# The last expert unit of a fused attention and expert kernel in two parts of 256 tokens, with another order of its neighbours' steps

## The edit

The last unit, (39, 1), is made in two parts of 256 tokens: two products `h_half` into banks of their own, two SiLUs, scalings and splits with signals of their own, and a `y_half` whose 12 matmuls take the two parts in turn, first for output features 0 to 127, then for 128 to 255, with a signal for each. The split of the unit before it, (38, 1), is put ahead of the last unit's SiLU. The eviction of the first 512 tokens (`fin` 0) is put behind the splits of the last unit, and both sets of `rows` behind `y_half`. The eviction of the last 512 tokens is one instruction for the lower features and two of 256 tokens for the upper, all on ScalarE, and the last two `rows` wait for one upper part each.

```diff
--- before.py
+++ after.py
@@ -132,33 +132,36 @@
     order = [(k, t) for k in range(BLOCKS - 2) for t in range(FTILES)]
     order += [(k, t) for t in range(FTILES) for k in range(BLOCKS - 2, BLOCKS)]
     spread = set()
+    ends = *order[-1],
     for n in range(UNITS + LAG):
         s += between.get(n, [])
         if n < UNITS:
             k, t = order[n]
             r = k + 1 - SHARED_BLOCKS
-            s.append(("h", k, t))
-            if n > 0:
+            if n == UNITS - 1:
+                s += [("g", *order[n - 1]), ("h_half", *ends, 0), ("h_half", *ends, 1)]
+            else:
+                s.append(("h", k, t))
+            if 0 < n < UNITS - 1:
                 s.append(("g", *order[n - 1]))
             if 0 <= r < ROUTED_BLOCKS and r not in spread:
                 spread.add(r)
                 s.append(("spread", r))
         if n == UNITS:
-            s.append(("g", *order[n - 1]))
+            s += [("g_half", *ends, 0), ("g_half", *ends, 1), ("fin", 0)]
         if n >= LAG:
             k, t = order[n - LAG]
-            s.append(("y", k, t))
+            s.append(("y_half" if n == UNITS + LAG - 1 else "y", k, t))
             if t == FTILES - 1 and k + SLOTS < BLOCKS:
                 s.append(("w", k + SLOTS))
-            if k == BLOCKS - 1:
-
-                s += [("fin", t)] if t == 0 else [("rows", 0, 0), ("rows", 0, 1), ("fin", t), ("rows", t, 0), ("rows", t, 1)]
+            if n == UNITS + LAG - 1:
+                s += [("fin_lower",), ("fin_upper", 0), ("fin_upper", 1)] + [("rows", i, r) for i in range(FTILES) for r in range(2)]
     return s
 
 
 SCHEDULE = schedule()
 BANKED = {"xt", "kv", "q", "halo", "v2", "s", "pt", "pv", "op", "feat", "logit", "rt", "mix", "sorted",
-          "logits", "turnl", "cwt", "h", "rows"}
+          "logits", "turnl", "cwt", "h", "h_half", "rows"}
 
 WITH_KEYS = {"kv", "halo", "sorted"}
 
@@ -362,6 +365,11 @@
         g_hi = sem("g_hi")
         g_ready = sem("g_ready")
         y_done = sem("y_done")
+        half_scaled = sem("half_scaled")
+        half_hi = sem("half_hi")
+        half_ready = sem("half_ready")
+        y_lower = sem("y_lower")
+        y_upper = sem("y_upper")
         yt_ready = [sem(f"yt_ready{t}") for t in range(FTILES)]
         out_stored = sem("out_stored")
         bank_full = [sem(f"bank_full{k}") for k in range(BANKS)]
@@ -435,6 +443,10 @@
 
         def half(s):
             return slice(s * DH, (s + 1) * DH)
+
+        def g_half(x, s):
+
+            return x[:, UNITS % 2, s * D:(s + 1) * D]
 
         def turned(t2):
 
@@ -839,6 +851,28 @@
                     last = passes(psum("h", k, t), (hi[:, cols], lo[:, cols]), (xhi[:, c], xlo[:, c]), c == 0, c == DC - 1)
                 full(last, "h", k, t)
 
+            def hidden_half(k, t, s):
+                wait_free("h_half", k, t, s)
+                hi, lo = ffn_h[:, k % SLOTS, :], ffn_l[:, k % SLOTS, :]
+                toks = slice(t * FT + s * D, t * FT + (s + 1) * D)
+                for c in range(DC):
+                    cols = slice(c * P, (c + 1) * P)
+                    last = passes(psum("h_half", k, t, s)[:, 0:D], (hi[:, cols], lo[:, cols]), (xh[:, c, toks], xl[:, c, toks]),
+                                  c == 0, c == DC - 1)
+                full(last, "h_half", k, t, s)
+
+            def mixture_half(k, t):
+
+                hi, lo = ffn_h[:, k % SLOTS, :], ffn_l[:, k % SLOTS, :]
+                for m, signal in enumerate((y_lower, y_upper)):
+                    cols = slice(DC * P + m * P, DC * P + (m + 1) * P)
+                    for s in range(2):
+                        if m == 0:
+                            pe.wait_ge(half_ready, s + 1)
+                        last = passes(ps[:, Y_BANK + 2 * t + m, s * D:(s + 1) * D], (hi[:, cols], lo[:, cols]),
+                                      (g_half(gh, s), g_half(gw, s)), False, s == 1)
+                    last.then_inc(signal, 1)
+
             def mixture(k, t):
 
                 n = nth["y", k, t]
@@ -856,12 +890,15 @@
                 for m in range(DC):
                     cols = slice(DC * P + m * P, DC * P + (m + 1) * P)
                     last = passes(ps[:, Y_BANK + 2 * t + m, :], (hi[:, cols], lo[:, cols]),
-                                  (gh[:, n % 2, :], gw[:, n % 2, :]), False, k == BLOCKS - 1)
+                                  (gh[:, n % 2, :], gw[:, n % 2, :]), False, k == BLOCKS - 1 and t == 0)
                 last.then_inc(y_done, 1)
 
             def turn_outputs(t, r):
                 wait_free("rows", t, r)
-                pe.wait_ge(yt_ready[t], DC)
+                if t == 0:
+                    pe.wait_ge(yt_ready[t], DC)
+                else:
+                    pe.wait_ge(yt_ready[t], 2 + r)
                 for j in range(2):
                     at = t * FT + (2 * r + j) * P
                     for m in range(DC):
@@ -872,7 +909,7 @@
             does = dict(
                 warm=warm, xt=xt, kv=keys_values, q=queries, halo=halo, v2=v2_rows, s=scores, pt=turn_probs, pv=outputs, op=out_product,
                 feat=features, logit=sort_logits, rt=turn_gate, mix=mix, sorted=sorted_kv,
-                logits=logits, h=hidden, y=mixture, rows=turn_outputs,
+                logits=logits, h=hidden, h_half=hidden_half, y=mixture, y_half=mixture_half, rows=turn_outputs,
                 turnl=turn_rows("turnl", lambda n: logit_t[:, n * P:(n + 1) * P], lambda t: wait_evicted(pe, "logits", t)),
                 cwt=turn_rows("cwt", lambda n: cwd[:, n].rearrange("p a d e -> p (a d e)"), lambda t: pe.wait_ge(r_step, R_STEPS)))
             for step in SCHEDULE:
@@ -1015,11 +1052,34 @@
 
             def finish(t):
 
-                act.wait_ge(y_done, nth["y", BLOCKS - 1, t])
+                act.wait_ge(y_done, nth["y", BLOCKS - 1, 0])
                 act.wait_ge(consts_ready, 1)
-                for m in range(DC if t == FTILES - 1 else 1):
-                    nc.scalar.activation(yt[:, m, t * FT:(t + 1) * FT], ps[:, Y_BANK + 2 * t + m, :], ACT.Identity, bias=sb2s[:, m:m + 1]
-                                         ).then_inc(yt_ready[t], 1)
+                nc.scalar.activation(yt[:, 0, t * FT:(t + 1) * FT], ps[:, Y_BANK + 2 * t, :], ACT.Identity, bias=sb2s[:, 0:1]
+                                     ).then_inc(yt_ready[t], 1)
+
+            def silu_half(k, t, s):
+                wait_full(act, "h_half", k, t, s)
+                if s == 0:
+                    act.wait_ge(g_ready, UNITS - 2)
+                nc.scalar.activation(g_half(hid, s), psum("h_half", k, t, s)[:, 0:D], ACT.Silu, bias=bias[:, k:k + 1]
+                                     ).then_inc(*free_of(("h_half", k, t, s)))
+
+            def half_high(k, t, s):
+
+                act.wait_ge(half_scaled, s + 1)
+                if s == 0:
+                    act.wait_ge(y_done, UNITS - 2)
+                nc.scalar.activation(g_half(gh, s), g_half(hid, s), ACT.Copy).then_inc(half_hi, 1)
+
+            def finish_lower():
+
+                act.wait_ge(y_lower, 1)
+                nc.scalar.activation(yt[:, 0, FT:OWN], ps[:, Y_BANK + 2, :], ACT.Identity, bias=sb2s[:, 0:1]).then_inc(yt_ready[1], 1)
+
+            def finish_upper(s):
+                act.wait_ge(y_upper, 1)
+                nc.scalar.activation(yt[:, 1, FT + s * D:FT + (s + 1) * D], ps[:, Y_BANK + 3, s * D:(s + 1) * D], ACT.Identity,
+                                     bias=sb2s[:, 1:2]).then_inc(yt_ready[1], 1)
 
             act.dma_start(ident, a["consts"][:, 0:P]).then_inc(ident_in, 16)
             load_x(act, 1)
@@ -1028,7 +1088,8 @@
             act.wait_ge(eps_ready, 1)
             nc.scalar.activation(first_std[:], eps[:], ACT.Sqrt)
             does = dict(norm=norm, xt=xt, kv=keys_values, q=queries, halo=halo, v2=v2_rows, exp=exp,
-                        pt=turn_probs, pv=outputs, gate=gate_exps, mix=mix, sorted=sorted_kv, logits=logits, weigh=weigh, w=w, h=silu, g=hidden_high, fin=finish)
+                        pt=turn_probs, pv=outputs, gate=gate_exps, mix=mix, sorted=sorted_kv, logits=logits, weigh=weigh, w=w, h=silu, g=hidden_high, fin=finish,
+                        h_half=silu_half, g_half=half_high, fin_lower=finish_lower, fin_upper=finish_upper)
             for step in SCHEDULE:
                 if step[0] in does:
                     does[step[0]](*step[1:])
@@ -1262,10 +1323,19 @@
                 nc.vector.tensor_tensor(gw[:, n % 2, :], hid[:, n % 2, :], gh[:, n % 2, :].bitcast(F32), ALU.subtract
                                         ).then_inc(g_ready, 1)
 
+            def scale_half(k, t, s):
+
+                wait_evicted(dve, "h_half", k, t, s)
+                nc.vector.tensor_tensor(g_half(hid, s), g_half(hid, s), cwb[:, (k - SHARED_BLOCKS) % 2, t * FT + s * D:t * FT + (s + 1) * D],
+                                        ALU.mult).then_inc(half_scaled, 1)
+
+            def half_low(k, t, s):
+
+                dve.wait_ge(half_hi, s + 1)
```

(7 more changed lines are left out.)

## What the kernel has to compute

```python
xn = layernorm(x)                              # x: (4, 2048, 256)
x = x + attention(xn) + experts(xn)            # attention: 16 heads, 4 local and 12 sorted buckets

def experts(xf):                               # 64 routed experts (top 8), width 64; 2 shared, width 512
    probs = softmax(xf @ router_w + router_b)
    tw, ti = top_k(probs, 8); tw = tw / tw.sum()
    for W1, B1, W2, B2, e in routed:           # cw is 0 for the tokens that did not choose e
        acc += cw[e][:, None] * (silu(xf @ W1 + B1) @ W2 + B2)
    return acc + sum(silu(xf @ W1 + B1) @ W2 + B2 for W1, B1, W2, B2 in shared)
```

## Baseline

| | |
|---|---|
| time, median of 3 runs | 486.4 us (485.24 to 486.87) |
| the profiled execution's own time, and its span | 484.64 us, 483.1 us (slowest core; the eight are at 479.9 to 483.1) |
| TensorE busy | 468.1 us, 97% of the span |
| VectorE, ScalarE, GpSimd busy | 331.0, 280.0, 113.9 us |
| chain of waits that ended last | TensorE 84%, VectorE 7%, "issue" 3%, ScalarE 2%, DMA 2% |
| granted TensorE clock, slowest core | 0.995 of full speed (1.00 from 462 to 479.8 us) |
| TensorE busy, 462 to 472 us | 10.00 of 10.00 us |
| TensorE busy, 472 to 476.1 us | 3.03 of 4.10 us |
| TensorE busy, 476.1 to 479.8 us | 1.99 of 3.70 us |
| TensorE busy, 479.8 to 483.1 us | 0 of 3.30 us |
| the four output stores | 256 KB each, 3.0 us from issue to landing (median; 2.8 to 3.7) |

### One profiled run, no edit

The page is one execution under the profiler, slowest core; times in us unless marked ns, Lnnn a source line. Parts: engine busy times, 40 slices in busy tenths (PEclk is TensorE's granted clock), DMA queues, the critical chain, the costliest instruction groups (busy, mean ns, idle before and its releaser), DMA issues.

```text
span 483.1 us, 10977 instructions; the slowest of 8 cores (479.9 to 483.1 us)
## 1 busy us (share of the span) xinstructions
PE 468.1 (97%) x3589; PEld 399.6 (83%) x3589; DVE 331.0 (69%) x602; ACT 280.0 (58%) x506; POOL 113.9 (24%) x105
## 2 busy tenths in 40 slices
PE   8899899999999999999999999999999999999994
PEld 8787798988889898898878888888788888888873
DVE  3857778887879868795752425667676677766664
ACT  2657248656686575866776455555555555555542
POOL 4274205004040130301331222222222222222200
PEclk9899999999999999999999999999999999999999
DMA  8943201001010010030120111111111112110003
GB/s 206 303 127 115 79 1 45 2 2 47 2 45 1 2 45 1 3 89 2 26 63 23 31 58 43 45 44 55 55 45 44 45 51 60 44 43 23 1 1 87
DMA packets 12726, 24.28 MB, mean 50 GB/s; under 512 B 1152, under 2 KB 5376, under 8 KB 12544
## 3 DMA queue, kind: packets, MB, share of 16 engines
q1 hardware_dynamic: 12096, 22.42, 15.8%
q10 hardware_dynamic: 576, 1.17, 1.0%
HBM read 20.44 MB, written 1.05 MB: 44 GB/s over the span
## 4 chain that ended last, share of the span: by engine, by line
PE 84%; DVE 7%; issue 3%; ACT 2%; DMA 2%; DVEq 0%; POOL 0%; ACTq 0%; POOLq 0%
PE ps L599 23%; PE ps L601 22%; PE ps L600 22%; PE ps L684 5%; PE ps L762 4%; PE ps L714 3%; PE ps L739 2%; DMA xb<-in_x 2%; PE ps L747 2%; PE ps L729 1%; DVE stats L1043 1%; DVE pr L1133 1%; DVE rmax L1131 1%; PE ps L786 1%; DVE rsum L1142 1%
## 5 line engine op out<-in xcount | busy, mean ns | idle before, releaser
L1003 ACT ACTIVATE slots_l<-ps,consts 128x512 f32<-128x512 f32 x80 | 55.0, 689 | 94.3 <-PE ps L601 93.4
L584 POOL TENSOR_TENSOR mixed_l<-rows_x,mixed_h 128x512 fp32r<-128x512 f32 x40 | 51.8, 1298 | 171.9 <-ACT mixed_h L994 171.9
L1256 DVE TENSOR_TENSOR slots_l<-slots_l 128x512 f32<-128x512 f32 x64 | 44.3, 692 | 55.2 <-ACT slots_l L1003 55.2
L1262 DVE TENSOR_TENSOR wl<-slots_l,wh 128x512 fp32r<-128x512 f32 x80 | 54.9, 686 | 30.5 <-ACT wh L1014 30.5
L599 PE MATMUL ps<-wh,mixed_h 128*128 128x512 f32 x160 | 63.0, 394 | 2.1 <-DVE wl L1262 1.9
L599 PE MATMUL ps<-xh,mixed_h 128*128 128x512 f32 x160 | 62.7, 392 | 0.0
L601 PE MATMUL ps<-wh,mixed_l 128*128 128x512 f32 x160 | 62.6, 391 | 0.0
L600 PE MATMUL ps<-wl,mixed_h 128*128 128x512 f32 x160 | 62.6, 391 | 0.0
L601 PE MATMUL ps<-xh,mixed_l 128*128 128x512 f32 x160 | 62.5, 391 | 0.0
L600 PE MATMUL ps<-xl,mixed_h 128*128 128x512 f32 x160 | 62.3, 389 | 0.0
L579 POOL TENSOR_TENSOR pr<-pr,rinv 128x512 f32<-128x512 f32 x20 | 20.8, 1044 | 150.9 <-DVE rinv L1144 150.9
(11 more groups left out here) (151 smaller groups left out, 946.0 us busy)
## 6 DMA issues: line engine op xcount, KB each, us to landing
rows_x<-in_block_w SPq DMA_DIRECT2D x40, 256.0 KB, 2.6
wst<-in_pair_w SPq DMA_DIRECT2D x8, 512.0 KB, 6.0
rows_x<-slots_l SPq DMA_DIRECT2D x32, 64.0 KB
featw<-in_feat_w SPq DMA_DIRECT2D x1, 1536.0 KB, 18.9
slots_l<-in_x SPq DMA_DIRECT2D x2, 512.0 KB, 13.4
acc<-in_own SPq DMA_DIRECT2D x1, 1024.0 KB, 21.1
out<-acc SPq DMA_DIRECT2D x4, 256.0 KB, 3.0
consts<-in_consts ACTq DMA_DIRECT2D x1, 566.0 KB, 13.3
```

The lines of the kernel that those rows point to most:

```text
L584: nc.gpsimd.tensor_tensor(ffn_l[:, k % SLOTS, :], stage[:, k % SLOTS, :], ffn_h[:, k % SLOTS, :].bitcast(F32), ALU.subtract).then_inc(bloc ...
L1003: nc.scalar.activation(hid[:, n % 2, :], psum("h", k, t), ACT.Silu, bias=bias[:, k:k + 1]).then_inc(*free_of(("h", k, t)))
L1256: nc.vector.tensor_tensor(src, src, cwb[:, r % 2, t * FT:(t + 1) * FT], ALU.mult).then_inc(hid_scaled, 1)
L1262: nc.vector.tensor_tensor(gw[:, n % 2, :], hid[:, n % 2, :], gh[:, n % 2, :].bitcast(F32), ALU.subtract).then_inc(g_ready, 1)
```

## Forecast, written ahead of the run

TensorE was taken to bound the expert stage until its last three products, then a chain over all engines. 1.15 us plus 0.4 to 0.5, about 1.6, less 0.2 for stores gave 1.4 us: 485.0 us, range 484.0 to 486.3.

## Timing with the edit

Change in run time: -0.28%.

The changed kernel takes 484.75 us (median of 12 runs; 486.11 us before, measured beside it). The ratio is 0.9972, with a 95% interval from 0.9964 to 0.998: 1.36 us faster, between 0.97 and 1.75 us. Of the 12 executions, one of the changed kernel (544.38 us) and two of the kernel before (500.77 and 546.49 us) were in a slower state, in which cores of one die run at a lower clock; the medians count them, the ratio does not.

A forecast was written before the change was run, and what follows sets the result against it.

The forecast's parts named there:

- The last product about 1.15 us earlier: End of the expert stage: the last product ends about 1.15 us earlier, with the cost of halving counted.
- the closed gap: TensorE before `y` of (38, 1): with its split ahead of the last unit's SiLU, about 1.2 us go.
- a slow first matmul: At `y` of (38, 1), with both parts of its split ready in time: some 0.1 us go.
- halving: Last unit's products: 24 of 256 columns take 2.9 us in place of 12 in 2.75, 0.15 us back.
- The rival in which the smaller products cost 0.19 us each: Last unit: 24 small products add 1.8 us against 1.2 saved, 487.0 us; slower by over 0.3% had 0.08.
- its halves' splits would fit under the product of (38, 1): Last unit's splits: they wait for `y` of (39, 0) to free their buffer, but fit under `y` of (38, 1).
- The end behind the last product: Lower features evicted under `y_half`, all four additions back to back: another 0.4 to 0.5 us gained.
- The stores: Program's end: the four stores come closer together and may queue, 0.2 us taken off the gain.

## Looking back

### Why the prediction was right

**The main cause.** The kernel became 1.36 us faster (0.97 to 1.75) because the stage behind the last expert units lost its idle time: from VectorE's last shuffle of token weights, an event ahead of the change, the last addition to the output ended after 13.31 us and not after 15.01, 1.70 us earlier (means of eight cores, which differ by at most 0.05 us within a kernel). Of this, 1.14 us lie ahead of the first addition (TensorE's gap before the product of the last unit but one, 1.07 us idle before and none after) and 0.56 us behind it (four additions back to back in 2.48 us, where before they were two pairs of 1.28 us with 0.47 us of idle time between). About 0.3 us of the 1.70 is given back by the output stores on cores whose stores run at their full rate.

**The last product about 1.15 us earlier: it held.** The prediction took 1.2 us for the closed gap, 0.1 us for a slow first matmul, and 0.15 us back for halving. The transposes behind the last product started 1.15 us earlier (10.13 us from the shuffle against 11.28, slowest cores), and the first addition started 1.14 us earlier. The halving cost what the attention stage's products of 256 columns had shown: in the changed kernel such matmuls start 0.12 us apart (475.15 and 475.27), the 12 of the last `h` took 1.43 us and the 12 of the last `y` 1.49 us, against 1.36 to 1.39 us for 6 of 512 columns, between 0.14 and 0.2 us in all. Of this, 0.06 us is not the halving itself but a first weight load that came late, as the first half was ready only just in time; where the same 12 matmuls found both halves ready, with the split of (38, 1) behind the halves' SiLUs, they took 1.43 us. The rival in which the smaller products cost 0.19 us each, as long as their weight loads, and the kernel takes 487.0 us, has no support in any trace here. Its 487.0 us also leaves out what the prediction adds behind the last product (0.4 to 0.5 us, less 0.2 us for the stores); with that it would be about 486.7 us.

The Trainium skill, "TensorE: Matmul & The Clock Gate", section "Wait — 56ns, not 53.3ns?", puts back-to-back starts of matmuls at the higher clock apart by the columns at 2.4 GHz and about 2.5 ns more. By it 256 columns would take 109 ns and 512 columns 216 ns (an estimate from that page). The traces agree with its proportion, and are a little longer: 0.12 and 0.23 us.

**What closed the gap: told too simply.** The prediction gave the 1.2 us to the new place of the neighbour's split. Of the last unit it said that its halves' splits would fit under the product of (38, 1), which held for the first and nearly for the second (its low part ended at 475.15, the last product started at 474.97), and it counted the halving as a cost of 0.15 us and as no gain. That place alone, with nothing else changed, brought 0.15 us at the first addition (11.82 us from the shuffle, against 11.97): the gap of 1.07 us came back as 0.94 us ahead of the very last product. With the eviction of the first 512 tokens moved behind the last unit's split too, the gap there was 0.71 us, and the first addition came 0.41 us earlier than before. Only with the last unit in halves was there none. As the change had both parts, the number of the prediction held all the same, though it gave the halves no share in it.

The reason is the last unit's own chain: SiLU on ScalarE, scaling on VectorE, then the split, 0.63 us on ScalarE and 0.69 us on VectorE in turn, with 0.10 to 0.15 us to pass on a signal each time. TensorE is busy meanwhile with the product of (38, 1), about 1.36 us. With the last unit whole and all else changed, its scaling ended at 473.54, after the last matmul of (39, 0), which frees the split's buffer, was over (473.22, its start plus its duration). The split started at 473.69, 0.63 us after the product of (38, 1), and TensorE started the last product 1.57 us after that. With the unit in halves, SiLU and scaling were over at 473.51, before the last matmul of (39, 0) was over (473.77). The split started at 473.87, 0.26 us after the product of (38, 1), and TensorE followed 1.10 us later: ScalarE's second half runs beside VectorE's first, and TensorE waits for the first half alone. So the last product came 0.84 us earlier behind that of (38, 1), 0.37 us by the earlier start of the split and 0.47 us by the overlap in it; less the cost of halving this is the difference of 0.72 us at the last addition.

Conversely, the halves in the old order left 0.65 us of gap. Both parts are needed together: 0.83 us of the 1.70 are lost without the new place of the split, 0.72 us without the halves.

**The end behind the last product: mis-sized by 0.1 us.** The forecast had 0.4 to 0.5 us there, and 1.6 us in all. The new evictions and the late transposes alone, in the kernel before, ended the last addition 0.57 us earlier and left the first where it was. The 0.47 us of idle time that the forecast rested on went, and the four additions themselves took 2.48 us back to back against 2.56 us in two pairs. VectorE, and no longer the evictions, then sets the pace: four additions of 0.62 us against 1.94 us for 16 transposes.

**The stores: right in kind, mis-sized by 0.1 us.** 0.2 us was taken off for stores that queue. With the first two of the four stores left out, the span ended 2.70 to 2.78 us after the last addition on all eight cores; with all four it took 3.05 to 3.12 us on six cores: 0.3 to 0.35 us for the queue. The core that arrives last took 2.68 to 2.72 us in the three kernels with the stores in two pairs (the kernel before, and the two with another order alone) and 3.05 to 3.09 us in the four with the new end. Over all eight cores the difference does not show (3.42 us on average before, 3.32 us after), because on many cores, six before and two after, the stores took 3.2 to 4.2 us for a reason that stays open; where it was looked at, the rate of the DMA engines had fallen from about 340 to about 210 GB/s. So how much of the queue's 0.3 us stands in the 1.36 us of the whole kernel is not shown.

**The sum.** 1.70 us less 0.3 us gives 1.4 us, against 1.36 us measured. That it comes so near is partly luck: the two misses of 0.1 us had opposite signs, and the interval (0.97 to 1.75 us) would hold 1.70 us too. The same sum fits the partial kernels: the order of the steps alone 0.41 us (0.08%; measured 0.04%, at most 0.15%), the last unit whole and all else changed 0.98 less 0.3 us (0.14%; measured 0.08%, at most 0.18%), the halves in the old order 0.87 less 0.3 us (0.12%; measured 0.02%, at most 0.17%). The times of these three alone tell none of them from no change; what tells them apart is the interval from the shuffle.

**Why the spans of the two profiles differ by 0.4 us only.** The profiled execution of the kernel before took 484.64 us, 1.47 us less than its median, and that of the changed kernel 484.25 us, 0.50 us less than its own. The cores come to the end stage at different times in either kernel, by as much as 3.8 us in one execution, and the granted clock of TensorE between 10 and 20 us goes with it. The busy time by stretch (us, then busy us of TensorE, its weight loads, VectorE, ScalarE and GpSimd, the granted clock, the DMA share and GB/s), for the changed kernel's slowest core, with a shuffle at 466.33 us:

```profile
10.00:20.00 10.00, 6.80 (x35) 6.16 (x34) 6.89 (x24) 3.58 (x9) 2.91 (x4) 0.70 1.02 338
```

and for its fastest, with a shuffle at 462.51 us:

```profile
10.00:20.00 10.00, 8.18 (x50) 6.62 (x49) 8.67 (x31) 6.62 (x14) 0.79 (x2) 1.00 1.02 314
```

In single microseconds, TensorE of the slowest core was busy for 0.38 us from 11 to 12 us and not at all from 12 to 14 us, and the granted clock was 0.98 from 13 to 14 us and 0.50, the lower of its two levels (1.2 GHz), from 14 to 20 us. On the fastest core it was never idle for so long (0.23 us busy from 12 to 13 us, and more in each of the others), and the clock stayed at 1.00 (2.4 GHz).

This is no part of the change, which is 450 us away. Cores with a mean clock of at least 0.998 show the gain without it: a median span of 480.95 us in 62 spans of the kernel before, and 479.55 us in 34 of the changed one, 1.4 us less. No run here made the early clock different on purpose, so how much of a core's lateness the clock causes stays open.

### What to carry to other kernels

A gap ahead of one product is not gained by feeding that product earlier, if the next one is fed by a chain that starts no sooner: follow the reordered chain through every later product before a gap is counted, and where two engines work on a piece in turn, cut the piece so that they overlap. In a change at the end of a kernel, measure from the last event that both kernels share on every core to the last computed piece of output; here that interval held within 0.07 us over the eight cores of every kernel, while the times of single executions of one kernel differ by over 0.3%. Then look at the stores by themselves: pieces of output that come faster than the DMA engines carry them queue, and give a part back.

### What the runs showed of the hardware

- A 512-token pass of the split takes 0.63 us on ScalarE and 0.69 us on VectorE, and a pair of halves 0.72 and 0.76 us, so cutting a pass of this size in two costs 0.07 to 0.1 us on the engine.
- Matmuls of 256 columns, each with a weight load recorded as 0.19 us, start 0.12 us apart, those of 512 columns 0.23 us apart.
- The four stores of one core reach about 340 GB/s together (1.05 MB in 3.1 us), and the span ended at least 3.05 us after the last addition; with two stores it was 2.70 to 2.78 us. On one core the rate fell to between 202 and 219 GB/s for 1.05 us with the engines busy, and the span ended 3.80 us after the last addition.
- Between 10 and 20 us after the start, when the DMA engines carried 302 to 355 GB/s on the 16 cores of the two profiles, some cores had a mean granted TensorE clock of 0.66 to 0.83 (part of the stretch at 0.50, the lower level), others 1.00, in one and the same execution. In the profile before, the four cores at 1.00 there began the last shuffle at 462.1 to 463.6 us, and the four at 0.83 at 464.4 to 465.3 us.
